# Two layers of attention and feed-forward on one core: the last gate and up columns as one stationary operand, and the projections' transposes one step later

### Which function is being tuned?

```python
# first layer, x of 4096 rows of 256 (32 tiles of 128 rows)
x = layer_norm(x + linear_attention(x), g1, b1)
gate = einsum('bsd,dh->bsh', x, Wg) + bg        # Wg, Wu: 256 x 682
up   = einsum('bsd,dh->bsh', x, Wu) + bu
ffn  = einsum('bsh,hd->bsd', silu(gate) * up, Wd) + bd
...                                             # beside it an fp4 feed-forward
# second layer
xn  = layernorm(x)
qkv = einsum('bnc,cd->bnd', xn, W_qkv) + b_qkv  # q, k: RMS norm per head
...                                             # light feed-forward beside it, then softmax attention
```

### What was edited?

The first 640 columns of the gate and up weights stay in their tiles. The last 42 of both go into one tile of 106 columns: gate in columns 0 to 41, up in columns 64 to 105 (columns 42 to 63 hold other up columns, whose results nobody reads). The sixth block is then two matmuls into one bank; ScalarE copies the up rows without the bias, and VectorE adds it in the product. In the projections TensorE's transpose goes from lag 4 to lag 5, and all that follows it is one step later too; statistics, power, normalisation and scores keep their lags.

```diff
-            by_rows(T["wg"], w["Wg"], C, loaded)
+            by_rows(T["wg"], w["Wg"][:, 0:WHOLE], C, loaded)
...
+            by_rows(T["wgu"][:, :, 0:LAST], w["Wg"][:, WHOLE:WHOLE + LAST], C, loaded)
+            by_rows(T["wgu"][:, :, LAST:UP_AT + LAST], w["Wu"][:, WHOLE + LAST - UP_AT:WHOLE + LAST], C, loaded)
...
+WHOLE, LAST, UP_AT = 640, 42, 64
...
-                    for j, wt in enumerate((T["wg"], T["wu"])):
+                    if r0 == WHOLE:
+
                         for ch in range(CC):
-                            last = pe.matmul(b[j][0:rows, :], wt[:, ch, r0:r0 + rows], x1T[:, ch, :], start=ch == 0, stop=ch == CC - 1)
+                            last = pe.matmul(b[0][0:UP_AT + LAST, :], T["wgu"][:, ch, :], x1T[:, ch, :], start=ch == 0, stop=ch == CC - 1)
+                    else:
+                        for j, wt in enumerate((T["wg"], T["wu"])):
+                            for ch in range(CC):
+                                last = pe.matmul(b[j][0:rows, :], wt[:, ch, r0:r0 + rows], x1T[:, ch, :], start=ch == 0, stop=ch == CC - 1)
...
+                    if rows == LAST:
+                        act.copy(tu[0:rows, n % 2, :], pair[pk][0][UP_AT:UP_AT + rows, :]).then_inc(S[f"pair_free{pk}"].sem, 1)
+                    else:
...
+                if rows == LAST:
+                    dve.scalar_tensor_tensor(hT[0:rows, n, :], tu[0:rows, n % 2, :], T["bu"][0:rows, n:n + 1], th[0:rows, n % 2, :], ALU.add, ALU.mult).then_inc(S["hT_ready"].sem, 1)
...
-    LAST_LAG = 17
+    LAST_LAG = 18
...
-                for f, lag in ((turn_parts, 15), (light, 14), (turn_hidden, 12), (turn, 4), (project, 6)):
+                for f, lag in ((turn_parts, 16), (light, 15), (turn_hidden, 13), (turn, 5), (project, 7)):
...
-                for f, lag in ((copy_turn, 5), (square, 8), (copy_parts, 16), (copy_hidden, 13), (keep_v, 7), (high, 13)):
+                for f, lag in ((copy_turn, 6), (square, 9), (copy_parts, 17), (copy_hidden, 14), (keep_v, 8), (high, 14)):
...
-                for f, lag in ((weigh, 13), (bias, 10), (lowest, 14)):
+                for f, lag in ((weigh, 14), (bias, 11), (lowest, 15)):
...
-                for f, lag in ((bias, 7), (hidden, 7), (rest, 14), (mean_square, 8), (stats, 0)):
+                for f, lag in ((bias, 8), (hidden, 8), (rest, 15), (mean_square, 9), (stats, 0)):
...
-                for f, lag in ((normalise, 4), (score, 5), (add_light, 14)):
+                for f, lag in ((normalise, 4), (score, 5), (add_light, 15)):
```

More of the change, by code:

```diff
@@ L226, in _ @@
             by_rows(T["wqkv"][:, :, 0:C], w["Wqkv"][:, 0:C], C, loaded)
-            by_rows(T["wg"], w["Wg"], C, loaded)
+            by_rows(T["wg"], w["Wg"][:, 0:WHOLE], C, loaded)
             load_x(6)
-            by_rows(T["wu"], w["Wu"], C, loaded)
+            by_rows(T["wu"], w["Wu"][:, 0:WHOLE], C, loaded)
+            by_rows(T["wgu"][:, :, 0:LAST], w["Wg"][:, WHOLE:WHOLE + LAST], C, loaded)
+            by_rows(T["wgu"][:, :, LAST:UP_AT + LAST], w["Wu"][:, WHOLE + LAST - UP_AT:WHOLE + LAST], C, loaded)
             by_rows(T["wd"], w["Wd"], T["HG"], loaded)
@@ L235, in _ @@
             by_rows(T["wproj"], w["W_proj"], C, loaded)
-            sp.wait_ge(loaded, 16 * (7 + len(T["rows"]) - 1))
+            sp.wait_ge(loaded, 16 * (9 + len(T["rows"]) - 1))
         @blk.tensor
@@ L455, in phase_mix @@
     HALF = HF // 2
+    assert HG == WHOLE + LAST
     GB, FB = blocks_of(HG), blocks_of(HF)
@@ L654, in step @@
                                    bias=T["bg"][0:rows, n:n + 1])
-                    act.activation(tu[0:rows, n % 2, :], pair[pk][1][0:rows, :], ACT.Identity,
-                                   bias=T["bu"][0:rows, n:n + 1]).then_inc(S[f"pair_free{pk}"].sem, 1)
+                    if rows == LAST:
+                        act.copy(tu[0:rows, n % 2, :], pair[pk][0][UP_AT:UP_AT + rows, :]).then_inc(S[f"pair_free{pk}"].sem, 1)
+                    else:
+                        act.activation(tu[0:rows, n % 2, :], pair[pk][1][0:rows, :], ACT.Identity,
+                                       bias=T["bu"][0:rows, n:n + 1]).then_inc(S[f"pair_free{pk}"].sem, 1)
             for kind, n in MIX_HEAD:
@@ L791, in gate_g @@
                 dve.wait_ge(S["out_ready"].sem, S["out_ready"].before(i, OUT_USE["D", GROUP - 1] + 1))
-                dve.tensor_tensor(hT[0:rows, n, :], tu[0:rows, n % 2, :], th[0:rows, n % 2, :], ALU.mult).then_inc(S["hT_ready"].sem, 1)
+                if rows == LAST:
+                    dve.scalar_tensor_tensor(hT[0:rows, n, :], tu[0:rows, n % 2, :], T["bu"][0:rows, n:n + 1], th[0:rows, n % 2, :], ALU.add, ALU.mult).then_inc(S["hT_ready"].sem, 1)
+                else:
+                    dve.tensor_tensor(hT[0:rows, n, :], tu[0:rows, n % 2, :], th[0:rows, n % 2, :], ALU.mult).then_inc(S["hT_ready"].sem, 1)
             def add_f(i, t):
@@ L1066, in _ @@
             for step in range(NT + LAST_LAG):
-                if step % G == 0 and 0 <= (step - 12) // G < NG:
-                    root((step - 12) // G)
-                    gelu((step - 12) // G)
-                for f, lag in ((copy_turn, 5), (square, 8), (copy_parts, 16), (copy_hidden, 13), (keep_v, 7), (high, 13)):
+                if step % G == 1 and 0 <= (step - 13) // G < NG:
+                    root((step - 13) // G)
+                    gelu((step - 13) // G)
+                for f, lag in ((copy_turn, 6), (square, 9), (copy_parts, 17), (copy_hidden, 14), (keep_v, 8), (high, 14)):
                     if 0 <= step - lag < NT:
@@ L1202, in _ @@
                     spread(step // G)
-                for f, lag in ((normalise, 4), (score, 5), (add_light, 14)):
+                for f, lag in ((normalise, 4), (score, 5), (add_light, 15)):
                     if 0 <= step - lag < NT:
                         f(step - lag)
[L1206 to L1209, removed]
+                if step % G == 1 and 0 <= (step - 13) // G < NG:
+                    invert((step - 13) // G)
+                if 0 <= step - 13 < NT:
+                    norm(step - 13)
             dve.wait_ge(o.sem, o.n)
@@ L1986, in build_program @@
         with ExitStack() as c0:
-            for n, s in (("wqkv", [P, CC, 3 * C]), ("wg", [P, CC, HG]), ("wu", [P, CC, HG]), ("wd", [P, 6, C]),
+            for n, s in (("wqkv", [P, CC, 3 * C]), ("wg", [P, CC, WHOLE]), ("wu", [P, CC, WHOLE]), ("wgu", [P, CC, UP_AT + LAST]), ("wd", [P, 6, C]),
                          ("wgq", [P, CC, HF]), ("wuq", [P, CC, HF]), ("wdq", [P, 6, C]), ("bkv", [P, 2 * C]),
```

### Where does the old version spend its time?

The page is one execution under the profiler, slowest core; times in us unless marked ns, Lnnn a source line. Parts: engine busy times, 40 slices in busy tenths (PEclk is TensorE's granted clock), DMA queues, the critical chain, the costliest instruction groups (busy, mean ns, idle before and its releaser), DMA issues. The chain is left out here.

```text
span 2158.6 us, 31747 instructions
## 1 busy us (share of the span) xinstructions
PE 1987.6 (92%) x10127; PEld 845.3 (39%) x10127; DVE 934.0 (43%) x2376; ACT 1399.8 (65%) x1944; POOL 284.9 (13%) x321
## 2 busy tenths in 40 slices
PE   6879999999999976777699999999999999999998
PEld 3545655655655643444122222222222222222237
DVE  7857878878878845776113331240000000000003
ACT  2433333333333313667699999999999999999962
POOL 1002303303303312444100000001000000000000
PEclk9989999999999989999799999999999999999999
DMA  9000000000000000233311011011011011001005
GB/s 271 1 0 1 1 0 0 0 0 0 0 0 0 0 8 20 91 115 101 96 31 31 16 31 30 16 31 49 17 30 30 15 30 30 18 26 30 15 1 166
DMA packets 59482, 72.56 MB, mean 34 GB/s; under 512 B 12830, under 2 KB 50888, under 8 KB 59400
## 3 DMA queue, kind: packets, MB, share of 16 engines
q1 hardware_dynamic: 54728, 69.91, 10.6%
q0 software_dynamic: 576, 1.57, 0.2%
q10 hardware_dynamic: 4096, 0.02, 0.1%
HBM read 45.38 MB, written 26.08 MB: 33 GB/s over the span
## 5 line engine op out<-in xcount | busy, mean ns | idle before, releaser
L1467 ACT ACTIVATE s_e<-s_sc 128x1024 f32<-128x1024 f32 (+1 forms) x1056 | 979.7, 1003 | 51.9 <-PE s_sc L1498 44.5
L1498 PE MATMUL s_sc<-s_q,s_k 99*128 99x512 bf16 x2048 | 535.8, 383 | 20.2 <-DMA s_q<-softmax_shift 18.4
L1510 PE MATMUL s_ob<-s_e,s_v 128*32 128x512 f32 x4096 | 545.6, 605 | 0.1
L1498 PEld LDWEIGHTS s_sc<-s_q,s_k 99*128 99x128 bf16 x2048 | 158.3, 98 | 527.0 <-ACT s_e L1467 390.2
L1622 DVE COPY s_o<-s_ob 128x512 f32<-128x512 f32 x32 | 22.1, 692 | 672.1 <-PE s_ob L1510 672.1
L1510 PEld LDWEIGHTS s_ob<-s_e,s_v 128*32 128x32 f32 x4096 | 80.8, 108 | 217.7 <-ACT s_e L1467 130.4
L653 ACT ACTIVATE m_th<-m_mm,t_bg 128x512 f32<-128x512 f32 (+1 forms) x48 | 33.0, 687 | 144.0 <-PE m_mm L577 144.0
L643 ACT ACTIVATE m_tf<-m_mm 128x352 f32<-128x352 f32 x64 | 29.6, 463 | 128.0 <-PE m_mm L544 127.9
L568 PE MATMUL m_out<-t_wdq,m_hqT 128*128 128x256 f32 (+1 forms) x384 | 94.4, 388 | 1.1 <-ACT m_hqT L600 1.1
L583 PE MATMUL m_out<-t_wd,m_hT 128*128 128x256 f32 (+1 forms) x384 | 94.5, 389 | 0.0
L544 PE MATMUL m_mm<-t_wgq,m_xqT 128*128 128x352 f32 x256 | 90.3, 476 | 3.9 <-DVEq L769 3.9
(11 more groups left out here) (298 smaller groups left out, 2492.2 us busy)
## 6 DMA issues: line engine op xcount, KB each, us to landing
qk_parts<-p_partsT SPq DMA_DIRECT2D x48, 256.0 KB, 3.0
s_q<-qk_parts SPq DMA_DIRECT2D x192, 64.0 KB
s_k<-qk_parts SPq DMA_DIRECT2D x192, 64.0 KB
t_x<-in_L_attn_x SPq DMA_DIRECT2D x8, 512.0 KB, 9.9
xn_rows<-p_xn SPq DMA_DIRECT2D x8, 512.0 KB, 2.9
x_rows<-t_x SPq DMA_DIRECT2D x8, 512.0 KB, 2.9
t_v<-x_rows SPq DMA_DIRECT2D x8, 512.0 KB, 7.5
out<-t_v SPq DMA_DIRECT2D x16, 256.0 KB, 2.3
```

The source lines that it names most:

```text
L1467: act.activation(ex_of(s)[:, 0:n], sc[s % BANKS_][:, 0:n], ACT.Exp, scale=D ** -0.5).then_inc(S["exp_done"].sem, 1)
L1498: last = pe.matmul(sc[s % BANKS_][:, j * 512:(j + 1) * 512], ks[h][:, kt * P:(kt + 1) * P], qs[h][:, qc * 512:(qc + 1) * 512], start=True, ...
L1510: last = pe.matmul(ob[h][32 * qc:32 * qc + 32, :], vh[h][:, kt, :], ex_of(s)[:, j * 512:(j + 1) * 512], start=kt == 0, stop=kt == KT - 1)
```

### How long did it take before?

| what | value |
|---|---|
| time, median of 3 runs (lowest to highest) | 2160.57 us (2158.55 to 2162.98) |
| the profiled execution: own time, span | 2160.37 us, 2158.6 us |
| busy over the span: TensorE, VectorE, ScalarE, GpSimd | 1987.6, 934.0, 1399.8, 284.9 us |
| mix, 400 to 550 us: TensorE, VectorE, ScalarE busy of 150 us | 142.30, 120.87, 50.30 us |
| projections, 900 to 940 us: TensorE, VectorE, ScalarE, GpSimd busy of 40 us | 32.45, 29.38, 26.02, 17.83 us |
| granted TensorE clock in these two stretches | 1.00, 0.96 |
| TensorE idle ahead of the projections' transposes (line 972), whole span | 51.3 us |

### What did the forecast say?

The prediction took TensorE to bound the mix and a ring of waits between TensorE and VectorE to bound the projections. It summed 2160.6 - 12 - 24 + 2 = 2126.6 us and predicted 2127 us, between 2110 and 2143.

### Did it help?

Faster: a run takes 1.6% less time than it did.

| what | before | after |
|---|---|---|
| time, median (lowest to highest) | 2160.38 us (2158.55 to 2162.98) | 2126.93 us (2125.18 to 2127.88) |
| span of the profiled execution | 2158.6 us | 2123.4 us |
| TensorE, VectorE, ScalarE busy | 1987.6, 934.0, 1399.8 us | 1974.0, 936.0, 1400.0 us |

The ratio is 0.9843, with an interval from 0.9826 to 0.986. The median of before has one run more in it than the one ahead of the prediction. The medians lie 33.5 us apart. The spans lie 35.2 us apart, since the profiled execution of after is the shortest of its four runs (2125.18 us).

What follows compares the result with a forecast made beforehand.

Steps and rivals of the forecast that it cites:

- The mix: Mix stage: TensorE sets the pace; 32 fewer matmul records free 13.8 us, of which 12 us is taken as gain.
- The ring: Projections: TensorE and VectorE wait for each other, 5.76 us a step; transposing a step later gives about 4.7 us.
- The ceiling of the waits: Projections: all TensorE waits for the normalised tile, 36.2 us in 25 times, are the most that can be gained.
- Two thirds of the ceiling: Projections: VectorE and ScalarE come near TensorE's pace, so only 24 us of the 36.2 us is gained.
- Two microseconds to fill: Projections: the pipeline, one step longer, costs about 2 us to fill.

### Why the time came out as predicted, and which steps were off

The change made the kernel 33.5 us faster, 2160.4 to 2126.9 us, close to the 2127 us that were forecast. The main cause is in the projections: TensorE no longer waits in each step for the tile that VectorE normalises in that step. These waits were 50.2 us in that stage and are 6.7 us after it. In the profiled executions, whose spans lie 35.2 us apart, the stage took 24.4 us less. The other 10.8 us are TensorE work that the mix no longer has. That the mix would give back TensorE's records and that the circle of waits would be cut was right. The size forecast for the projections came from a ceiling that was too low and a share of it that was too high, and the cost of the longer pipeline was put too high; that these nearly cancelled is luck.

**The mix: right in its mechanism, 12 us forecast, 10.8 us measured.** The forecast was that TensorE sets the pace and that 32 matmul records of 0.43 us go, 13.8 us in all, most of which VectorE would let through. With the two matmuls of the sixth block issued twice, and nothing else put back, the kernel took 2137.3 us, 10.4 us more. Of the 3 us between 13.8 and 10.8, part went into a new wait of TensorE for VectorE's rounded tile. From 150 to 790 us it is 2.4 us in seven times (total us, times, longest us), and in the same stretch the kernel before showed none:

```profile
PE m_tp L540 <- DVE m_xq L83: 2.4, 7, 0.4
```

**The ring: right.** The forecast was that transpose, projection, bias and normalisation wait for one another in a circle, and that the transpose one step later cuts it, to about 4.7 us a step. The step fell from 5.76 to 4.49 us. With the normalisation put one step later as well, so that the circle is closed again, the kernel took 2150.9 us, 24.0 us more, and the waits were back at 44.8 us.

**The ceiling of the waits: wrong.** The forecast called 36.2 us in 25 times "all such waits". That was the stretch from 840 to 1030 us; the stage begins at about 790 us, and in it there were 50.2 us in 30 times. The page of before had the larger figure, 51.3 us of idle time ahead of these transposes in the whole span. Without the first wait, 6.7 us before and after, 43.5 us could go. What was left out lies in the filling of the pipeline. There is little other work there: from the fourth to the twelfth tile the transposes took 46.6 us before (821.04 to 867.64) and 32.2 us after (807.69 to 839.90), a gain of 14.4 us in eight tiles; the three ahead of them gained 2.6 us. The twenty tiles behind them took 123.7 us before (867.64 to 991.36) and 115.1 us after (839.90 to 955.00), a gain of 8.6 us only.

**Two thirds of the ceiling: half of the reason was right, the size came out by luck.** The forecast took a share because VectorE and ScalarE, with its bursts in every fourth step, come near to TensorE's pace; it worked out no wait. ScalarE's burst, a square root and a gelu with a table load of 1.28 us each, is what holds TensorE now: the new waits for ScalarE's copies are 19.6 us in eight times. For VectorE, once the stage has started, TensorE waits only 0.2 us. With a Relu in place of the gelu, which takes the table loads out of each group, the changed kernel took 2101.5 us, 25.4 us less; the same edit in the kernel before was worth 2.9 us.

The clock adds to the wait. Behind three of the four waits of 3.05 or 3.06 us the granted clock falls for a while, as the view by windows shows (busy us and instructions of each engine, granted clock, DMA share, GB/s):

```profile
core 0: us, PE busy (x) PEld busy (x) DVE busy (x) ACT busy (x) POOL busy (x), PEclk, DMA share, GB/s
860.00:869.50 9.50, 6.54 (x31) 3.58 (x29) 8.95 (x24) 7.55 (x13) 7.05 (x7) 1.00 0.66 222
869.50:880.00 10.50, 10.29 (x49) 6.42 (x50) 7.40 (x18) 7.31 (x16) 3.12 (x5) 0.84 0.01 2
915.90:926.00 10.10, 10.06 (x45) 6.48 (x46) 6.14 (x16) 5.96 (x14) 2.90 (x4) 0.71 0.00 0
```

Two of them end at 869.59 and 915.94 us, and TensorE then runs partly at 1.2 GHz: the four projection records at 918.77 us took 3.36 us, where they take 1.88 us at full clock. A group of four steps, from the transpose at 863.14 to the one at 886.31 us, took 23.17 us. The last such group, 933.52 to 955.00 us, has the same wait of 3.06 us but no slow records, and took 21.48 us: 4 x 4.49 = 17.96 us of steps, 3.06 us of waiting and 0.46 us more. So the clock cost 1.69 us in the first. Before, a group took 24.33 us (893.66 to 917.99), and 26.02 us (867.64 to 893.66) where its clock fell too. So of the 6.37 us by which the group of 24.33 us exceeded four steps of 4.49 us, 5.21 us were spent again on ScalarE's burst and its wake, and too low a ceiling met too high a share.

The Trainium skill, in "TensorE: Matmul & The Clock Gate", Part 1, says that the clock is halved when the engine has idled; the traces agree in part, with 0.84 and 0.71 granted behind waits of 3.05 and 3.06 us, while behind the one that ended at 939.97 us the records are at full speed.

**Two microseconds to fill: too much, and in the wrong place.** The filling became shorter, since the ring's waits went from it. It is the emptying, from the last transpose to the last parts' transpose, that grew: 41.9 us before (991.5 to 1033.4), 43.1 us after (955.1 to 998.2), 1.2 us more. Where the pipeline kept its added step but the circle was closed again, the stage took 259.9 us against 259.5 before, so the added step cost about 0.4 us there.

### What carries over to other kernels?

Look for two engines that work through the same loop of steps and each wait for the other within one step: here such a step took both turns one behind the other, 5.76 us, and one step of lag between the two brought it to 4.49 us, without a wait of TensorE. Before forecasting the gain, look for what the slack was hiding: the table loads of a third engine, whose removal was worth 2.9 us before, were worth 25.4 us once the slack was gone. Count waits over the whole stage, its filling included, since here two thirds of the transposes' gain, 17.0 of 25.6 us, lay in the first twelve of 32 tiles.

### What did the runs show of the hardware?

A table load took 1.28 us on ScalarE, and the activation behind it began 0.01 us after its end (934.71 + 1.28 = 935.99, then 936.00). The Trainium skill, in "ScalarE: Activation LUTs", section "What ACT_TABLE_LOAD costs", gives about 1283 ns for the load and about 1380 ns for a drain, 2.66 us in all for a switch. The trace agrees with the load; the drain doesn't show here, as the square root ended at 936.40 and the next load began at 936.42 us, so a switch is 1.3 us in this kernel.

A matmul record with 512 columns takes 592 ns with 42, 106 or 128 stationary columns (no record of the two weights was under 592 ns before), so two narrow operands beside one another cost as much as one.

In the projections from 860 to 960 us the granted clock was 0.97 before, 0.93 after, and 0.99 with the Relu. TensorE was busy for 78.68, 85.81 and 90.04 of these 100 us. So the clock didn't follow how busy the engine was in all. In these three kernels it was lower where the single waits were longer: the longest that recur in this stretch are 2.3 us before, 3.06 us after, and 1.09 us with the Relu. That this length is the cause was not tried by itself.
